# A four-layer graph network: the second convolution's bias on GpSimd, attention's running sums in PSUM

### What is the reference?

```python
# layer 0, twice (the second convolution: h = relu of the first, W2, b2)
h = x @ W
agg = segment_sum(h[src] * (dis[src] * dis[dst])[:, None], dst) + h * (dis * dis)[:, None]
h = agg + b
# after layer 0
x = layernorm(x + h)
...
# layer 2: attention, H = 3 heads of 128; every node has an edge to itself as well
msg = attn[:, :, None] * (x @ W).reshape(n, H, 128)[row2]
agg = segment_sum(msg, col2)
y = (agg.reshape(n, 384) + gat_bias) @ lin_W + lin_b
h = x + y
x2 = (h - mean) * rsqrt(var + eps) * ln_g + ln_b
x = layernorm(x + x2)
# layer 3 begins with x @ W1, 128 to 64 columns
```

### Which lines change?

In the second convolution a new GpSimd stage adds the bias to the loaded residual in SBUF, and VectorE's own addition of the bias goes. The negated mean of the norm is kept in PSUM by one more small VectorE instruction (`minus`). Factors, normalisation and store come a step later, with a third `z` buffer. In attention's pass the running sums are written to `run`, three banks of PSUM, instead of in place; the sums stored for later use are taken from `u`, which then also holds the own rows, so that the own weights are zeroed at some places; `p_g` shares `p_o`'s bank and `p_c` one of `p_t`, to make room; and several stages change their place in the lists.

```diff
                 elif not self.deep and not (edges is None and not after and not self.plain):
-                    self.z_s = [sb(f"{n}_z{s}", [P, G * (m if after else k)])[:, :] for s in range(2)]
+                    self.z_s = [sb(f"{n}_z{s}", [P, G * (m if after else k)])[:, :] for s in range(3 if self.normal else 2)]
...
                     self.norm = Norm(sb, f"{n}_norm", r)
-                self.link, self.link_f = Steps(self.m_.link, 2 if self.normal else 1), Steps(self.m_.factor_step, 1)
+                self.link, self.link_f = Steps(self.m_.link, 2 if self.deep else 1), Steps(self.m_.factor_step, 1)
...
                 m, width = self.m_, (self.m if self.after else self.k)
-                z = split(self.z_s[b.s % len(self.z_s)], p, j, width)
...
                 if self.normal:
-                    self.link.at(b)
-                    nc.vector.wait_ge(m.loaded_c[b.s], (b.pair + 1) * DMA)
+                    nc.vector.wait_ge(m.gained, b.n + 1)
...
                                 in1=res[:, q, :], op0=ALU.mult, op1=ALU.add)
                     else:
                         last = nc.vector.tensor_tensor(z, source, res, ALU.add)
-                    last.then_inc(m.link, 1)
-                    nc.vector.wait_ge(m.link, self.link.count())
-                    nc.vector.tensor_tensor(z, z, row_of(self.bias_ps, p, j), ALU.add).then_inc(m.rows_ready, 1)
+                    last.then_inc(m.rows_ready, 1)
...
+                if not self.deep:
+                    self.link.at(b)
                 nc.vector.wait_ge(m.summed_b if self.deep else m.rows_ready, b.n + 1)
-                self.norm.variance(self.link, self.norm_in[b.s], b, m.varied)
+                self.norm.variance(self.link, self.norm_in[b.n % len(self.norm_in)], b, m.varied)
...
-                self.norm.factors(self.link_f, b, self.m_.factored)
+                self.norm.factors(self.link_f, b, self.m_.factored, minus=None if self.deep else self.minus[b.s])
...
+
+
+
+            def add_bias(self, b):
+
+                p, j = self.r.pj(b)
+                m = self.m_
+                nc.gpsimd.wait_ge(m.loaded_c[b.s], (b.pair + 1) * DMA)
+                res = split(self.res_s[b.s], p, j)
+                nc.gpsimd.tensor_tensor(res, res, row_of(self.row_bias, p, j), ALU.add).then_inc(m.gained, 1)
...
-                    return self.on(lag, every, (self.factors, 2), (self.rows, 1), (self.variance, 1))
+                    return self.on(lag, every, (self.factors, 3), (self.rows, 1), (self.variance, 1))
...
-                    return self.on(lag, every, (self.evacuate, 0)), self.on(lag, every, (self.normalise, 2), (self.root, 1))
+                    return self.on(lag, every, (self.root, 2), (self.evacuate, 0)), self.on(lag, every, (self.normalise, 3))
...
+                    if node.normal and not node.deep:
+                        node.minus = [edges.more(node.r.per) for _ in range(2)]
+                    elif node.deep or node.plain:
                         node.bias_ps = edges.more(node.row_bias.shape[1])
                         bias_rows.append((node.bias_ps, node.row_bias))
...
+                        elif normal:
+                            pipeline(pool, [(gather, 0, NBE), *in_a((na.add_bias, 2)),
+                                            *(stage for node, lag, every in nodes for stage in node.on(lag, every, (node.add_bias, 2)))])
...
-                        late = 3 if normal else 2
+                        late = 4 if normal else 2
...
-                            stages += [*in_a((na.factors, 2)), factors, *in_a((na.combine, 0), (na.rows, 1)), rows,
+                            stages += [*in_a((na.combine, 0), (na.factors, 3)), factors, *in_a((na.rows, 1)), rows,
...
-                            normalise, root = behind
-                            stages = [*ahead, *in_a((na.evacuate, 0), (na.normalise, 2)), normalise, *in_a((na.root, 1)), root]
+                            stages = in_a((na.root, 2)) + ahead + in_a((na.evacuate, 0), (na.normalise, 3)) + behind
...
+                self.p_g = self.p_o[:, 0:G * H1] if self.a else ps(f"{n}_p_g", [P, G * H1])
...
                     pe.wait_ge(m.evacuated_b, b.n)
+                    if self.a:
+                        pe.wait_ge(m.finished, b.n)
                 turn_rows(self.p_o, self.o_s[b.s], p, j, D).then_inc(m.turned_b, 1)
...
+                        nc.vector.tensor_scalar(first_jump[:, :], over[:, :], -1.0, 1.0, ALU.mult, ALU.add)
...
-                        nc.vector.tensor_tensor(weight_own[:, :, 0:T], run[:, :, :], power_own[:, :, :], ALU.mult)
+                        done(nc.vector.tensor_tensor(weight_own[:, :, 0:T], run[:, :, :], power_own[:, :, :], ALU.mult))
+                        done(nc.vector.tensor_tensor(weight_own[:, :, 0:T], weight_own[:, :, 0:T], heads(first_jump), ALU.mult))
...
-                firsts, joined = sb("firsts", [P, HD]), sb("joined", [P, HD])
+                firsts, joined, last = sb("firsts", [P, HD]), sb("joined", [P, HD]), sb("last", [P, HD])
+                run = ps("run", [P, CH * HD])
                 p_t = [ps(f"p_t{i}", [P, SLOTS]) for i in range(3)]
-                p_m, p_c = ps("p_m", [P, SLOTS]), ps("p_c", [P, HD])
+                p_m, p_c = ps("p_m", [P, SLOTS]), p_t[0][:, 0:HD]
...
                         def store_sums(b):
-                            sp.wait_ge(summed, b.n + 1)
-                            sp.dma_start(rows_a.rows(raw, b), split(acc[b.s4], P, CH, HD)).then_inc(raw_stored[b.s4], DMA)
+
+                            sp.wait_ge(m.combined, b.n + 1)
+                            sp.dma_start(rows_a.rows(raw, b), split(u[b.s], P, CH, HD)).then_inc(raw_stored[b.s4], DMA)
...
                         def add_up(b):
 
                             dve.wait_ge(weighed, b.n + 1)
+                            if b.after(1):
+                                dve.wait_ge(m.combined, b.n)
                             for c in range(CH):
                                 for h in range(3):
-                                    here = head(acc[b.s4], c, h)
-                                    before = (head(acc[b.s4], c - 1, h) if c else
-                                              head(acc[b.s4 - 1], CH - 1, h) if b.after(1) else here)
+                                    new = head(acc[b.s4], c, h)
+                                    before = head(run, c - 1, h) if c else head(run, CH - 1, h) if b.after(1) else new
                                     if b.after(1) or c:
                                         dve.wait_ge(run_step, b.n * 3 * CH + 3 * c + h - 2)
                                     nc.vector.scalar_tensor_tensor(
-                                        out=here, in0=before, scalar=cont[:, bass.ds(b.n * CH + c, 1)], in1=here,
+                                        out=head(run, c, h), in0=before, scalar=cont[:, bass.ds(b.n * CH + c, 1)], in1=new,
                                         op0=ALU.mult, op1=ALU.add).then_inc(run_step, 1)
                             dve.wait_ge(run_step, (b.n + 1) * 3 * CH)
                             dve.sem_inc(summed, 1)
...
-                                dve.sem_inc(tails_ready, 1)
+                                dve.wait_ge(m.combined, NBE)
+                                nc.vector.tensor_copy(last[:, :], run[:, (CH - 1) * HD:CH * HD]).then_inc(tails_ready, 1)
...
-                                sums = split(acc[b.s4], P, CH, HD)
+                                sums = split(run, P, CH, HD)
                             dve.wait_ge(m.owned, b.n + 1)
                             if b.after(2):
                                 dve.wait_ge(m.turned, b.n - 1)
+                                dve.wait_ge(raw_stored[(b.n - 2) % UNROLL], ((b.n - 2) // UNROLL + 1) * DMA)
                             nc.vector.tensor_tensor(split(u[b.s], P, CH, HD), sums, split(own_w[b.s], P, CH, HD), ALU.add
                                                     ).then_inc(m.combined, 1)
...
-                        pipeline(dve, [(rows, 3, NBA), (n.stats_1, 3, NBA), (add_own, 1, NBA), (n.factors_2, 6, NBA), (n.gain, 5, NBA),
-                                       (n.add_x, 5, NBA), (n.stats_2, 5, NBA), (n.factors_1, 3, NBA), (n.out_rows, 8, NBA)])
+                        pipeline(dve, [(rows, 3, NBA), (n.stats_1, 3, NBA), (add_own, 1, NBA), (n.out_rows, 8, NBA), (n.factors_2, 6, NBA),
+                                       (n.gain, 5, NBA), (n.add_x, 5, NBA), (n.stats_2, 5, NBA), (n.factors_1, 3, NBA)])
...
+                                pe.wait_ge(m.evacuated, NBE)
+                                nc.tensor.matmul(p_c, link_up[:, :], last[:, :], start=True, stop=True).then_inc(tails_summed, 1)
...
-                        pipeline(pe, [(n.next_weight, 8, NBA), (n.turn_out, 7, NBA), (multiply, 2, NBA), (sum_tails, 1, NBA),
-                                      (turn, 1, NBA)])
```

(35 more changed lines are left out.)

### What does the profiler show before the change?

The page is one execution under the profiler, slowest core; times in us unless marked ns, Lnnn a source line. Parts: engine busy times, 40 slices in busy tenths (PEclk is TensorE's granted clock), DMA queues, the critical chain, the costliest instruction groups (busy, mean ns, idle before and its releaser), DMA issues. The chain is left out here.

```text
span 10919.7 us, 142990 instructions
## 1 busy us (share of the span) xinstructions
PE 6652.8 (61%) x32436; PEld 5462.8 (50%) x32436; DVE 8627.9 (79%) x34472; ACT 5948.1 (54%) x14065; POOL 7167.3 (66%) x6604
## 2 busy tenths in 40 slices
PE   7027766657777465667773566568645766565544
PEld 3026655555655455567773555557523544332222
DVE  8349899995666899989998999986566977785554
ACT  0016556556777899988984666654312543333322
POOL 5746533327777787866664667657676767676777
PEclk9569967668888555568886767766655766675555
DMA  3889866662222677744442444446544644442222
GB/s 92 298 294 315 287 238 234 237 211 71 74 75 71 197 219 222 219 146 141 141 137 82 138 138 139 141 127 185 139 100 121 187 133 114 120 141 81 70 68 65
DMA packets 1019506, 1694.52 MB, mean 155 GB/s; under 512 B 304878, under 2 KB 535081, under 8 KB 1018595
## 3 DMA queue, kind: packets, MB, share of 16 engines
q1 hardware_dynamic: 782752, 1361.06, 37.3%
q0 software_dynamic: 175936, 218.82, 9.5%
q10 hardware_dynamic: 59970, 105.49, 2.8%
HBM read 988.03 MB, written 707.78 MB: 155 GB/s over the span
## 5 line engine op out<-in xcount | busy, mean ns | idle before, releaser
L1309 POOL DMA_INDIRECT g_got<-scaled,row_src x2352 | 2225.7, 946 | 896.8 <-issue 714.5
L880 DVE SCALAR_TENSOR_TENSOR g_sums<-g_got,first,g_sums 128x128 f32<-128x128 f32 (+3 forms) x3136 | 876.2, 279 | 895.7 <-DMA g_got<-scaled,row_src 884.8
L588 PE MATMUL g_a_p_z<-sb_L_gnn_W,g_a_u_t 128*128 128x128 f32 (+3 forms) x2574 | 637.8, 391 | 655.7 <-DVE g_sums L1053 285.2
L1164 ACT COPY g_a_u_t<-g_a_p_t 128x512 f32<-128x512 f32 (+3 forms) x495 | 225.0, 455 | 1278.8 <-PE g_a_p_t L579 718.5
L588 PE MATMUL g_bb_p_z<-sb_L_gnn_W,g_bb_u_t 128*128 128x128 f32 (+2 forms) x4302 | 831.8, 360 | 110.6 <-DVE g_bb_z L1058 68.3
L588 PEld LDWEIGHTS g_a_p_z<-sb_L_gnn_W,g_a_u_t 128*128 128x128 f32 (+1 forms) x2574 | 475.6, 262 | 828.1 <-ACT g_a_u_t L1164 364.9
L884 DVE SCALAR_TENSOR_TENSOR g_sums<-g_sums,cont,g_got 128x128 f32<-128x128 f32 (+3 forms) x3128 | 883.7, 283 | 0.1
L1309 POOL DMA_INDIRECT g_got<-wide,row_src x392 | 369.7, 943 | 715.7 <-DVE g_a_own L1018 588.4
L588 PEld LDWEIGHTS g_bb_p_z<-sb_L_gnn_W,g_bb_u_t 128*128 128x128 f32 x4302 | 738.1, 257 | 182.9 <-issue 171.9
L1164 ACT COPY g_bb_u_t<-g_bb_p_t 128x1024 f32<-128x1024 f32 (+2 forms) x294 | 233.6, 795 | 944.5 <-PE g_bb_p_t L579 939.4
L2367 POOL DMA_INDIRECT gb_got<-x,row_src x392 | 536.9, 1370 | 240.7 <-POOLq L174 136.2
(11 more groups left out here) (493 smaller groups left out, 24072.7 us busy)
## 6 DMA issues: line engine op xcount, KB each, us to landing
raw<-gb_acc SPq DMA_DIRECT2D x98, 768.0 KB, 3.9
xs<-f_o ACTq DMA_DIRECT2D x97, 516.0 KB
f_x<-in_x ACTq DMA_DIRECT2D x97, 512.0 KB
g_bb_own<-in_x SPq DMA_DIRECT2D x97, 512.0 KB
wide<-g_bb_o SPq DMA_DIRECT2D x97, 512.0 KB
g_bb_own<-wide SPq DMA_DIRECT2D x97, 512.0 KB
g_bb_res<-in_x SPq DMA_DIRECT2D x97, 512.0 KB, 6.4
x<-g_bb_o SPq DMA_DIRECT2D x97, 512.0 KB
```

Source lines behind the costliest of these rows:

```text
L588: last = nc.tensor.matmul(dst_psum[0:p, q * g * width:(q * g + n) * width], turned_tile[0:n * k, q * P:q * P + p], weight[0:n * k, 0:n * w ...
L880: nc.vector.scalar_tensor_tensor(out=self.firsts, in0=new, scalar=first[:, col], in1=self.firsts, op0=ALU.mult, op1=ALU.add).then_inc(run_ ...
L1164: last = nc.scalar.copy(to, source)
L1309: pool.indirect_dma_start(got[b.s4][:, c * row:(c + 1) * row], None, table, bass.IndirectOffsetOnAxis(ap=index[:, b.n * CH + c:b.n * CH + ...
```

### How long did it take before?

| | before |
|---|---|
| time, median of 3 (us) | 10919.0 |
| the profiled execution's own time (us) | 10921.41 |
| its span (us) | 10919.7 |
| DVE busy over the span | 8627.9 us, 79% |
| POOL (GpSimd) busy over the span | 7167.3 us, 66% |
| ACT (ScalarE) busy over the span | 5948.1 us, 54% |
| second convolution, 1345 to 2437 us: DVE busy of 1092 us | 1056.49 us |
| the same: PE, ACT, POOL busy | 711.23, 653.61, 356.33 us |
| the same: DMA share, GB/s | 0.68, 232 |
| attention's pass, 5870 to 7250 us: DVE busy of 1380 us | 1329.22 us |
| the same: PE, ACT, POOL busy | 814.91, 867.84, 959.40 us |
| the same: DMA share, GB/s | 0.41, 137 |

### What did the forecast say?

Both changed passes were taken as bound by VectorE; 170 us from the second convolution plus 190 from attention's pass make 360, less 30 for new waits, giving 10590 us, range 10520 to 10720 in 8 cases of 10.

### Did it help?

New time over old: 0.9639, so faster.

The changed kernel takes 10529.53 us (median of 8 runs, 10516.94 to 10537.64), the kernel before beside it 10920.59 us: a ratio of 0.9639, 95% interval 0.9628 to 0.9649, or 391 us less. The forecast was 10590 us with a range of 10520 to 10720.

A forecast was written before the change was run, and what follows sets the result against it.

The forecast's parts named there:

- Both passes are bound by VectorE: Second convolution and attention's pass: VectorE busy 1056 of 1092 and 1329 of 1380 us, so work leaving it shortens the time.
- VectorE was held by GpSimd in attention's pass, since both operands lay in SBUF: Attention's running sums: median 340 ns, up to 4804 ns under GpSimd's multiplications; one operand in PSUM should end the hold.
- The twelve sums of a step in attention's pass should take 4.1 us, so about 1.95 us a step goes: Attention's pass: twelve sums took 6.0 us and should take 4.1; about 1.95 us x 98 = 190 us saved.
- Thirty us off for new waits in the whole kernel: Whole kernel: 30 us taken off the 360 us gain for new waits, as from later stores and loads.
- In the second convolution the time falls by the two additions, 1.75 us a step, 170 us: Second convolution: about 1.85 us a step goes, two small `minus` instructions return about 0.1; 1.75 us x 98 = 170 us.
- VectorE's large instructions there keep their time beside GpSimd: Second convolution: large VectorE instructions have one operand in PSUM; such a one kept its 1.22 us beside working GpSimd.
- The shorter step could starve the loads: Second convolution: the same bytes in a shorter step make about 275 GB/s of 232, a risk for loads.
- The strongest way to a slower end, the hold moving to the additions that still read two SBUF operands: Held time moves to those VectorE additions while GpSimd's bias delays rows and gathers: about 10990 us; any slower end 0.04.

### Why was the prediction right, and where it missed?

The direction and the range held: 10590 us forecast, within 10520 to 10720, and 10529.53 measured, which is 10 us from the faster end of the range. The main cause of the gain in attention's pass is that VectorE's running sums, with one operand in PSUM, are no longer held while GpSimd works in SBUF: with the running sums put back into SBUF and nothing else changed, the kernel took 10903.06 us, 373 us more. The main cause in the second convolution is VectorE's two bias additions going, but only together with the norm a step later: that part alone brought 196 us (10725.51 us), and the bias on GpSimd in the old order only 45 us (10876.75 us).

- *Both passes are bound by VectorE.* Right. VectorE is busy for 868 of 888 us in the new second convolution and for 1044 of 1186 us in attention's new pass.
- *VectorE was held by GpSimd in attention's pass, since both operands lay in SBUF.* Right. The longest sum went from 4804 ns to 360 ns in PSUM (the pass's first three apart, which still read both inputs from SBUF and took up to 2924 ns), back to 4831 ns in SBUF. With GpSimd's arithmetic cut to a few columns, twelve sums in SBUF took 3.27 us instead of 6.55. This is what the Trainium skill states in "SBUF — State Buffer", section "Who interferes with whom": a VectorE instruction with two SBUF inputs contends with a GpSimd one that reads SBUF, and one with at most one SBUF input, outside the two-port modes, does not. By that rule, the trace agrees: beside GpSimd's multiplications the sums with one operand in PSUM took 351 ns in the median and 360 ns at most.
- *The twelve sums of a step in attention's pass should take 4.1 us, so about 1.95 us a step goes.* The term was mis-sized. I multiplied a duration by twelve, but neighbours begin 0.26 us apart, and twelve take 3.17 us. The hold had cost 2.8 us a step (6.01 less 3.17), about 280 us in 98 steps, not 190; over the whole pass VectorE's time in the sums fell from 599.6 to 313.3 us.
- *Thirty us off for new waits in the whole kernel.* Also mis-sized, in the other direction. The sums are now stored from the tile that the next addition writes, later in the step, and SyncE's list has the second load of x behind that store. VectorE waits 88.6 us for it. With this load ahead of the store the kernel takes 10452.28 us. So 280 us less some 80 leave about 200, where the prediction had 190 less 30, and the window became 205 us shorter. The two errors partly cancelled, and that the time lies within the range is in part luck: without this wait it is 10452.28 us, below the range's 10520.
- *In the second convolution the time falls by the two additions, 1.75 us a step, 170 us.* The size was nearly right: 2.1 us a step, 204 us in the pass's window. But this step left out a condition. I costed the bias, and took the delay of the norm as free and the negated mean as a small price. With the bias moved alone the kernel took 10876.75 us: VectorE then waited 0.85 us a step for ScalarE's square roots, and the norm's two small instructions with both inputs in SBUF were held by GpSimd for another 0.80 us. The later norm removes both: with it, and without the negated mean in PSUM, VectorE had no wait for a square root and the two instructions took 252 and 170 ns in the mean. The negated mean in PSUM made no difference in that order (10524.75 us without it).
- *VectorE's large instructions there keep their time beside GpSimd.* Right: 1.22 us for 1024 columns, as before. That the small ones would not was missed.
- *The shorter step could starve the loads.* It did not. The pass moved 285 GB/s at a DMA share of 0.83, and VectorE had no wait for a load in it. GpSimd waited 53.1 us for the residual, off the path.
- *The strongest way to a slower end, the hold moving to the additions that still read two SBUF operands.* It did not occur: the three such additions of attention's pass have means of 692, 686 and 695 ns, against 692, 685 and 692.

### What carries over to other kernels?

When work moves from VectorE to GpSimd, look at every VectorE instruction that may fall beside it and reads two inputs from SBUF, the smallest as well: an instruction of four elements a row took 2.08 us, to the end of GpSimd's addition of 2.35 us, instead of 0.16. One operand in PSUM (attention's sums), or a place in the order where the two do not meet (the norm's small instructions), ended it here. Read the length of a run of instructions from its start-to-start spacing, not from the median of one. And whenever a store comes to wait for something later, see what stands behind it in the same queue.

### What did the runs show of the hardware?

- The hold works both ways. In the changed kernel with its running sums put back into SBUF, a gather that GpSimd issued 0.13 us after VectorE's 1536-column addition began took 2.44 us, and ended 0.81 us after it, while the next gather, alone, took 0.94 us; with one operand in PSUM, a gather that began within the same addition took 0.98 us. The mean of all 392 gathers of attention's pass was 1370 ns in the kernel before and 1001 ns in the changed one. The Trainium skill, "SBUF — State Buffer", section "Who interferes with whom", infers that an addition of two tensors does not keep GpSimd from preparing such a gather; here the gather took longer beside one, and the measurement decides. Whether it was held in its preparation or in reading its indices was not told apart.
- A plain copy can be held as well, with a single input. The copy of 384 columns from SBUF to SBUF took 2372 ns beside two additions of GpSimd (2.50 us together), 329 ns in the kernel where GpSimd's arithmetic was cut to a few columns, and 524 ns from PSUM beside the same two additions. Each is a single instruction. The Trainium skill, "SBUF — State Buffer", section "Who interferes with whom", counts a copy among the instructions that can take the shared ports in the two-port modes, when its operands meet their conditions; by that rule, the trace agrees.
- VectorE's statistics of the norm, with one SBUF input, were not held: 0.87 us for four of them at 6501.14 us of the kernel before, though GpSimd's multiplications began within them. With the bias moved alone, eight of them that began 0.12 us into GpSimd's addition at 1909.72 us took 1.61 us, as they did in the kernel before with no arithmetic of GpSimd beside them.
